# A convolution and LoRA FFN kernel: rows transposed by TensorE and normalised by GpSimd, LoRA B in the FFN phase, packed and filled preparation

## The chip, the cores and the metric

One Trainium2 chip, all 8 cores, one program on each with 1024 of the 8192 rows. No core talks to another. The metric is the device time in microseconds of the slowest core.

## What is computed

Each row of the input has 4096 elements. A layer norm of the row is convolved (causally, along the row) with a kernel K of 4096 taps, which is made from a state-space model with 64 complex states, plus D times the row. The result is normalised again and added to the row. Then comes an FFN step with a base matrix and two LoRA terms, one picked by a gate for each core's rows and one shared:

```
x = x + ln(s4(ln(x)))                       # s4(v) = causal_conv(v, K) + D * v
h = ln(x)
f = h @ kernel + bias + (h @ A_eff.T) @ B_eff.T + (h @ A_s.T) @ B_s.T
x = x + ln(f)
```

A_eff and B_eff are sums over 16 LoRAs (rank 32) weighted by the gate; their shapes are 32 x 4096.

## The kernel before

A core has 8 tiles of 128 rows. Everything is written engine by engine with semaphores, so each engine's order is the order of the code.

**Preparation.** DVE computes a few small vectors of the state-space model (L684 to L765), TensorE builds a 128 x 128 matrix (pm0, L463 to L466) and squares it 17 times (L473, L474, copied by DVE at L803), with products for the input map xo (L485) and the output map gy (L497) between. L503 and L504 make the taps and the carry matrix ob. A DMA that reads the row of taps with overlapping offsets spreads it over the partitions (band, L328), and TensorE and DVE make the Toeplitz block tb of it (L570, L852). Beside it DVE takes the statistics of tile 0 and 1 (bn_piece, L772). Fifteen small inputs come by DMAs of their own (L299 to L314).

**The loop** (i = 0 to 10). For tile i, conv(i) walks over 8 groups of 512 columns: the state of the group (pst, L519 and L523, copied to sst by ACT, L1022) and the convolution within it (pconv, L529 and L534, four banks), which DVE evacuates (L867) and ACT squares (L1027). Then come the statistics, the residual in two halves (L884, squared by ACT at L1037) and the second layer norm, n2b (L1050). The normalised rows have to stand feature by feature: both norms are transposed by DMA on SP's queue (transpose1 L318 from n1b, transpose2 L323 from n2b) into n2fm. The first norm, n1b, is made by ACT (L994) one tile ahead; DVE takes its statistics two tiles ahead (L772), after the residual. From tile 3 on TensorE sends 16 matmuls that nobody reads ahead of conv (L508). FFN column 0 of tile i - 3 (ffn_first, L555) and the LoRA A product of tile i - 1 (L543) follow conv(i) on TensorE. LoRA A is summed with the gate in i = 0 and 1 (L587).

**LoRA B.** Its first 512 columns are summed before the loop (L566), from a load early in the preparation. The rest is loaded near the end of the loop (lbr, L435) and summed after it in seven groups of four matmuls (L610), ahead of the FFN.

**FFN.** Columns 1 to 4 (L626, L633), 512 wide, with weights prefetched by GpSimd's queue (lbuf, L438) as their place comes free; then columns 5 to 7 tile by tile (L653), the last norm and the output.

GpSimd issues casting DMAs only: lora_a, the shared LoRA and the first part of lora_bt, then weights, held back by waits for the DMA transposes.

## Time and profile before

| | us |
|---|---|
| runs | 734.56, 738.41, 820.74 (median 738.41) |
| profiled execution | 733.36 |
| its span (slowest core, core 4) | 731.8 |
| spans of the cores | 717.6 to 731.8 |
| PE, DVE, ACT, POOL busy | 618.0, 252.9, 252.1, 42.8 |

The 820.74 us run is a disturbed one. Times in the views are microseconds from the start of the span of core 4. PE is TensorE, PEld its weight loads, DVE VectorE, ACT ScalarE, POOL GpSimd, SP SyncE. In a timeline a row has its start, its length, the engine and line, what it writes and reads, and in brackets how long the engine had waited and for what. A mean length of a pipelined matmul is longer than its share of the engine.

### The profile page before, as it was taken

What the parts mean: (1) busy time and instruction counts of PE and PEld (TensorE: products, weight loads), DVE (VectorE), ACT (ScalarE), POOL (GpSimd) and SP (SyncE); (2) the same over time, 40 slices, a digit from 0 to 9 for tenths busy, and PEclk for the clock granted to TensorE, in tenths of its full rate; (3) what the DMA queues carried; (4) which work ended last, traced back from release to release, by engine and by line L of the source; (5) the groups of instructions that cost most, each with busy time, mean ns of one, the idle gap of its engine ahead of it and who ended that gap; (6) DMA issues with size and microseconds to landing.
All of it is one profiled execution on the core that took longest, in us unless ns stands there. A gap on an engine that the chain in (4) does not pass through costs nothing.

```text
span 731.8 us, 9536 instructions; the slowest of 8 cores (717.6 to 731.8 us)
## 1 busy us (share of the span) xinstructions
PE 618.0 (84%) x3335; PEld 316.0 (43%) x3335; DVE 252.9 (35%) x614; ACT 252.1 (34%) x461; POOL 42.8 (6%) x82
## 2 busy tenths in 40 slices
PE   0872724559888989599999999999999999999992
PEld 0860423335554544244444444444444444444441
DVE  4473356667767642000030030030030044433343
ACT  1030575578878765020030030030021043333333
POOL 1200100000000000201101100021000000000000
PEclk9975667679998999989999999999999999999997
DMA  6999799988999599898895795579997079999994
GB/s 188 254 155 104 126 215 262 280 239 227 290 264 291 100 227 244 159 178 141 135 219 92 129 209 103 85 162 168 172 200 263 1 219 278 302 294 309 316 333 174
DMA packets 98212, 148.34 MB, mean 203 GB/s; under 512 B 74643, under 2 KB 75604, under 8 KB 93524
## 3 DMA queue, kind: packets, MB, share of 16 engines
q1 hardware_dynamic: 83062, 105.27, 50.6%
q0 software_dynamic: 15104, 42.47, 37.4%
q8 instruction: 27, 0.44, 0.3%
q14 instruction: 19, 0.16, 0.1%
...
## 4 chain that ended last, share of the span: by engine, by line
PE 67%; DMA 8%; ACT 7%; DVE 6%; SPq 4%; issue 4%; another core or an unknown queue 2%; DVEq 0%; ACTq 0%; POOL 0%; POOLq 0%
PE pffn L626 26%; PE pffn L653 23%; PE pffn L633 4%; PE pconv L529 4%; DMA xb<-u 3%; SPq L323 2%; ACT n1b L994 2%; DMA lbr<-lora_bt 2%; DVE bnst L772 2%; ACT n2b L1050 1%; PE psq L473 1%; PE pst L519 1%; DMA n2fm<-n2b 1%; PE pconv L534 1%
## 5 line engine op out<-in xcount | busy, mean ns | idle before, releaser
L626 PE MATMUL pffn<-lbuf,n2fm 128*128 128x512 bf16 x896 | 194.2, 379 | 0.1
L626 PEld LDWEIGHTS pffn<-lbuf,n2fm 128*128 128x128 bf16 x896 | 87.5, 98 | 106.2 <-issue 1.0
L653 PE MATMUL pffn<-w,n2fm 128*128 128x512 bf16 x512 | 113.1, 379 | 0.0
L933 DVE TENSOR_SCALAR_CACHE_REDUCE fst<-pffn 128x512 f32<-128x512 f32 x32 | 22.1, 691 | 221.2 <-PE pffn L637 221.2
L1071 ACT ACTIVATE fjunk<-fst 128x512 bf16<-128x512 f32 x32 | 20.2, 631 | 206.4 <-DVE fst L933 206.4
L653 PEld LDWEIGHTS pffn<-w,n2fm 128*128 128x128 bf16 x512 | 50.0, 98 | 60.5
L867 DVE SCALAR_TENSOR_TENSOR ya<-xb,ds,pconv 128x512 f32<-128x512 f32 x64 | 47.8, 747 | 43.9 <-PE pconv L534 37.9
L555 PE MATMUL pff<-lbuf,n2fm 128*128 128x512 bf16 x256 | 56.6, 379 | 1.7 <-DVE fst L905 1.1
L653 PE MATMUL pffn<-lbuf,n2fm 128*128 128x512 bf16 x256 | 56.6, 379 | 0.0
L529 PE MATMUL pconv<-tb,n2fm 128*128 128x512 bf16 (+3 forms) x256 | 54.5, 343 | 0.0
L1087 ACT ACTIVATE fr<-fr,nbf,rsf 128x1024 f32<-128x1024 f32 x32 | 37.1, 1231 | 43.6 <-DMA fr<-f_scr 41.7
L438 POOL DMA_DIRECT2D lbuf<-wk x48 | 25.5, 532 | 318.6 <-PE pffn L626 185.9
L1027 ACT ACTIVATE tra<-ya 128x512 bf16<-128x512 f32 x64 | 40.3, 630 | 8.7 <-DVE ya L867 7.8
L523 PE MATMUL pst<-sst,a 128*128 128x128 bf16 x48 | 11.7, 244 | 37.1 <-ACT sst L1022 37.1
L772 DVE BATCH_NORM_STATS2 bnst<-xb 128x6 f32<-128x512 f32 x64 | 40.8, 680 | 4.4 <-DMA xb<-u 4.4
L1080 ACT ACTIVATE fjunk<-fr 128x512 bf16<-128x512 f32 x24 | 14.9, 624 | 72.6 <-DVE fr L939 72.6
L555 PEld LDWEIGHTS pff<-lbuf,n2fm 128*128 128x128 bf16 x256 | 24.9, 98 | 31.2 <-issue 2.3
L653 PEld LDWEIGHTS pffn<-lbuf,n2fm 128*128 128x128 bf16 x256 | 25.0, 98 | 30.3
L884 DVE SCALAR_TENSOR_TENSOR xb<-ya,rsy,xb 128x2048 f32<-128x2048 f32 x16 | 37.0, 2346 | 0.2 <-issue 0.2
L519 PE MATMUL pst<-n2fm,rb 128*128 128x128 bf16 x224 | 25.2, 243 | 13.3 <-DMA n2fm<-n1b 12.1
L994 ACT ACTIVATE n1b<-xb,nb,rs 128x4096 bf16<-128x4096 f32 x8 | 30.3, 3791 | 15.4 <-DMA n2fm<-n1b 14.7
L964 DVE TENSOR_TENSOR x1a<-fr,x1a 128x1024 f32<-128x1024 f32 x20 | 23.2, 1220 | 33.3 <-ACT fr L1087 19.6
...
## 6 DMA issues: line engine op xcount, KB each, us to landing
...
```

What stands on the lines that cost most here:

```text
L519: i = t.matmul(out=sslot(sidx), lhsT=rb[:, P * k:P * k + P], rhs=fmcol(NLOC * cc + k, t_i), start=(k == 0), stop=(k == NLOC - 1 and cc == 0))
L529: i = t.matmul(out=pconv[idx % 4][:, P * k:CH], lhsT=fmcol(NLOC * cc + k, t_i), rhs=tb[:, 0:CH - P * k], start=(k == 0), stop=(cc == 0 and ...
L555: i = t.matmul(out=pff[:, :], lhsT=fmcol(f, t_i), rhs=lbuf[:, 512 * f:512 * f + 512], start=(f == 0), stop=False)
L626: i = t.matmul(out=pffn[t2][:, :], lhsT=fmcol(f, t2), rhs=lbuf[:, 512 * f:512 * f + 512], start=(f == 0), stop=False)
L633: i = t.matmul(out=pffn[t2][:, :], lhsT=fmcol(f, t2), rhs=lbuf[:, 512 * f:512 * f + 512], start=False, stop=False)
L653: t.matmul(out=pffn[n % 8][:, :], lhsT=fmcol(f, t2), rhs=wsrc[:, 512 * f:512 * f + 512], start=(f == 0), stop=False)
L772: v.bn_stats(out=bnst[t_i % 2][:, 6 * gg:6 * gg + 6], in_=xb[t_i % 3][:, CH * gg:CH * gg + CH]).then_inc(v_bn, 1)
L867: v.scalar_tensor_tensor(out=ya[:, CH * gg:CH * gg + CH], in0=xbt[:, CH * gg:CH * gg + CH], scalar=ds[:, i:i + 1], op0=OP.mult, in1=pconv[ ...
L884: v.scalar_tensor_tensor(out=xbt[:, hc], in0=ya[:, hc], scalar=rsy[:, i:i + 1], op0=OP.mult, in1=xbt[:, hc], op1=OP.add, accum_out=sh2[:, ...
L994: s.activation(out=n1b[:, :], in_=xb[t_i % 3][:, :], func=AF.Identity, bias=nb1[:, c1], scale=rs1[:, c1]).then_inc(a_n1, 1)
L1027: s.activation(out=tra[:, CH * ((gg - 1) % 4):CH * ((gg - 1) % 4) + CH], in_=ya[:, CH * (gg - 1):CH * gg], func=AF.Square, scale=QS, accum ...
L1087: s.activation(out=fr[:, 1024 * q:1024 * q + 1024], in_=fr[:, 1024 * q:1024 * q + 1024], func=AF.Identity, bias=nbf[:, t2:t2 + 1], scale=r ...
```

## The change

**Rows of the convolution.** GpSimd makes n1b (norm1, new L407), in four quarters of 1024 columns. TensorE transposes it: after group cc of conv(i), transpose_group(i + 1, cc) multiplies four 128 x 128 blocks with the identity into one bank, ptr, and ACT (groups 0, 1, 3, 5, 7) or DVE (2, 4, 6) copies the bank into n2fm. pconv has three banks now, not four. Tile 0 is transposed before the loop with two banks. The scale of tile i + 1 (ln1_finish) stands on DVE ahead of tile i's evacuations, and the statistics of tile 1 come after the transposes of tile 0, those of tile 2 in tile 0's turn. The 16 unread matmuls of L508 are gone, and the DMA transposes of n1b.

**LoRA B.** Columns 0 to 1023 are summed in i = 1. The other six groups are summed inside FFN column 1, after each tile's bank is evacuated, from a load into w6 that is issued behind the weights of column 1. LoRA A's sums move to i = 1 and 2, its first products to i = 3; the loads of w5 are moved.

**Preparation.** Inputs are packed into colpack, rot and eyeb. The shared LoRA A is loaded whole and spread by GpSimd (COPY). The band's DMA is issued by ACT. TensorE gets unread matmuls of 512 columns (keep_busy): 33 ahead of the m0 products, 4 behind them, 2 (or 1) a squaring, 10 ahead of the band's product.

```diff
+WARM_ROWS = 33
+WARM_M0 = 4
+WARM_BAND = 10
+ACT_TR = (0, 1, 3, 5, 7)
+DVE_TR = (2, 4, 6)
+NCV = 3
...
-            t.wait_ge(d_pb, 32)
+            def keep_busy(count):
+                for _k in range(count):
+                    t.matmul(out=pax[:, :], lhsT=tra[:, 3 * CH:3 * CH + P], rhs=tra[:, 3 * CH:4 * CH], start=True, stop=True)
...
+            keep_busy(WARM_ROWS)
             t.wait_ge(v_pro, VP["rows"])
...
+                if i != N_XO + 1:
+                    keep_busy(1 if 7 <= i <= N_XO else 2)
...
+            def transpose_group(t_i, g_i):
+                t.wait_ge(g_n1, 4 * t_i + g_i // 2 + 1)
+                if t_i == 0 and g_i >= 2:
+                    t.wait_ge(*tr_done(0, g_i - 2))
+                if t_i >= 1:
+                    t.wait_ge(*(tr_done(t_i, g_i - 1) if g_i >= 1 else tr_done(t_i - 1, 7 if t_i > 1 else 6)))
+                bank = tr_bank0[g_i % 2] if t_i == 0 else ptr
+                for k in range(NLOC):
+                    i = t.matmul(out=bank[:, P * k:P * k + P], lhsT=n1b[:, 512 * g_i + P * k:512 * g_i + P * k + P],
+                                 rhs=identb, start=True, stop=True)
+                i.then_inc(t_tr, 1)
...
-                if t_i >= 3:
-                    for _k in range(16):
-                        t.matmul(out=pst[0][:, :], lhsT=rb[:, 0:P], rhs=tb[:, :], start=True, stop=True)
-                t.wait_ge(d_tr1, 16 * (t_i + 1))
...
+                    if t_i + 1 < TT:
+                        transpose_group(t_i + 1, cc)
```

GpSimd's norm and one of DVE's and of ACT's changed places:

```diff
+            def norm1(t_i):
+                g.wait_ge(v_l1, L1 * t_i + 4)
+                for q in range(4):
+                    if t_i >= 1:
+                        g.wait_ge(t_tr, NCH * (t_i - 1) + 2 * q + 2)
+                    g.tensor_scalar(out=n1b[:, 1024 * q:1024 * q + 1024], in0=xb[t_i % 3][:, 1024 * q:1024 * q + 1024],
+                                    scalar1=rs1[:, t_i:t_i + 1], scalar2=nb1[:, t_i:t_i + 1],
+                                    op0=OP.mult, op1=OP.add).then_inc(g_n1, 1)
...
+                    if 1 <= i < TT - 1:
+                        ln1_finish(i + 1)
                     v.wait_ge(v_l1, L1 * i + 4)
...
+                        if i + 1 < TT and gg in DVE_TR:
+                            v.wait_ge(t_tr, NCH * (i + 1) + gg + 1)
+                            v.tensor_copy(out=trout(i + 1, gg), in_=ptr[:, :]).then_inc(v_tr, 1)
...
+                        if i + 1 < TT and gg - 1 in ACT_TR:
+                            s.wait_ge(t_tr, NCH * (i + 1) + gg)
+                            s.activation(out=trout(i + 1, gg - 1), in_=ptr[:, :], func=AF.Identity).then_inc(a_tr, 1)
...
-                    if i != 1 and i < TT - 1:
-                        norm1(tn)
```

LoRA B in FFN column 1, and its load behind column 1's weights (kg == 2 * NG):

```diff
+                    if oc == 1 and t2 >= 2:
+                        if t2 == 2:
+                            t.wait_ge(d_lb, 64)
+                        t.wait_ge(v_f, t2 - 1)
+                        for k in range(4):
+                            i = t.matmul(out=pffn[t2 - 2][0:NS, :], lhsT=ghl[:, NS * k:NS * k + NS],
+                                         rhs=w6[:, LB1 * k + 512 * (t2 - 2):LB1 * k + 512 * (t2 - 1)],
+                                         start=(k == 0), stop=(k == 3))
+                        i.then_inc(t_lb, 1)
...
+                    for k in range(4):
+                        g.dma_start(out=w6[:, LB1 * k:LB1 * k + LB1], in_=lora_bt[P * k:P * k + P, LB0:D]).then_inc(d_lb, 16)
```

On TensorE, one group of conv stands so before (pst the state, pconv the convolution; in brackets the semaphores waited for):

```order
L519 MATMUL pst<-n2fm,rb 128x128 [waits a_s]
L519 MATMUL pst<-n2fm,rb 128x128 x3
L523 MATMUL pst<-sst,a 128x128 [waits a_s]
L529 MATMUL pconv<-tb,n2fm 128x512 [waits v_yev]
L529 MATMUL pconv<-tb,n2fm 128x384
L529 MATMUL pconv<-tb,n2fm 128x256
L529 MATMUL pconv<-tb,n2fm 128x128
L534 MATMUL pconv<-ob,sst 128x512
```

and so after, the same group, with the transposes of the next tile's group behind it:

```order
L533 MATMUL pst<-n2fm,rb 128x128 [waits a_tr,a_s]
L533 MATMUL pst<-n2fm,rb 128x128 x3
L537 MATMUL pst<-sst,a 128x128 [waits a_s]
L543 MATMUL pconv<-tb,n2fm 128x512 [waits v_yev]
L543 MATMUL pconv<-tb,n2fm 128x384
L543 MATMUL pconv<-tb,n2fm 128x256
L543 MATMUL pconv<-tb,n2fm 128x128
L548 MATMUL pconv<-ob,sst 128x512
L520 MATMUL ptr<-eyeb_s,n1b 128x128 [waits g_n1,a_tr]
L520 MATMUL ptr<-eyeb_s,n1b 128x128 x3
```

Four matmuls of 128 columns into ptr have come in, and wait for GpSimd's quarter (g_n1) and for the copy of the group before (a_tr or v_tr); everything of the next group stands behind them.

On ACT, n2b of tile 1 and the first groups of tile 2, before (sst the state, tra the squares):

```order
L1050 ACTIVATE n2b<-xb,nb,rs 128x4096 [waits v_l2,d_tr2]
L1014 ACTIVATE sd<-mv,epsc 128x1 [waits v_l1]
L1022 ACTIVATE sst<-pst 128x128 [waits t_s,t_conv] x2
L1027 ACTIVATE tra,ysq<-ya 128x512 [waits v_yev,v_ly]
L1022 ACTIVATE sst<-pst 128x128 [waits t_s,t_conv]
L1027 ACTIVATE tra,ysq<-ya 128x512 [waits v_yev]
```

and after:

```order
L1085 ACTIVATE n2b<-xb,nb,rs 128x4096 [waits v_l2,d_tr2]
L1037 ACTIVATE sd<-mv,epsc 128x1 [waits v_l1]
L1048 ACTIVATE sst<-pst 128x128 [waits t_s,t_conv]
L1042 ACTIVATE n2fm<-ptr 128x512 [waits t_tr]
L1048 ACTIVATE sst<-pst 128x128 [waits t_s,t_conv]
L1053 ACTIVATE tra,ysq<-ya 128x512 [waits v_yev,v_ly]
L1042 ACTIVATE n2fm<-ptr 128x512 [waits t_tr]
L1048 ACTIVATE sst<-pst 128x128 [waits t_s,t_conv]
L1053 ACTIVATE tra,ysq<-ya 128x512 [waits v_yev]
```

The square root of tile 3's statistics (L1037) stands behind n2b, as before; GpSimd's norm of that tile and the first transpose copy (n2fm<-ptr) now depend on it.

On GpSimd, the start of the queue before:

```order
L404 DMA n2fm<-lora_a 128x4096 [waits d_u0]
L404 DMA n2fm<-lora_a 128x4096 x3
L405 DMA astk<-lora_ast 128x32x32
L407 DMA bstk<-lora_bst 32x4096
L409 DMA n2fm<-lora_bt 128x512 x4
L438 DMA lbuf<-wk 128x2048 [waits d_tr1]
L438 DMA lbuf<-wk 128x2048
L438 DMA lbuf<-wk 128x2048 [waits d_tr1]
L438 DMA lbuf<-wk 128x2048 x3
L438 DMA lbuf<-wk 128x2048 [waits d_tr2]
```

and after:

```order
L392 DMA n2fm<-lora_ast 128x1024 [waits d_rot,d_cst]
L393 DMA bstk<-lora_bst 32x4096
L388 DMA n2fm<-lora_a 128x4096 x4
L397 DMA n2fm<-lora_bt 128x1024 x4
L399 COPY astk<-n2fm 128x32x32 [waits d_lsh]
L407 TENSOR_SCALAR n1b<-xb,rs,nb 128x1024 [waits v_l1]
L407 TENSOR_SCALAR n1b<-xb,rs,nb 128x1024 x3
L407 TENSOR_SCALAR n1b<-xb,rs,nb 128x1024 [waits v_l1,t_tr]
L407 TENSOR_SCALAR n1b<-xb,rs,nb 128x1024 [waits t_tr] x3
L439 DMA lbuf<-wk 128x2048 x2
L407 TENSOR_SCALAR n1b<-xb,rs,nb 128x1024 [waits v_l1,t_tr]
```

The four quarters of a tile (TENSOR_SCALAR) stand ahead of each pair of weight blocks, and these are no longer held by the DMA transposes.

## Rows read from the trace of the kernel before

**Rows 1.** Windows by stage: length; busy PE PEld DVE ACT POOL; granted clock; DMA share; GB/s.
```profile
0.00:80.22 80.22, 38.73 (x148) 30.15 (x149) 38.11 (x119) 16.03 (x27) 7.84 (x16) 0.78 1.02 168
80.22:284.20 203.98, 154.77 (x1212) 93.56 (x1213) 130.36 (x305) 150.55 (x268) 4.24 (x8) 0.84 0.94 236
319.15:547.61 228.46, 228.38 (x1058) 103.28 (x1058) 21.68 (x62) 22.29 (x61) 24.93 (x47) 1.00 0.85 151
```

**Rows 2.** Preparation: timelines of DVE and of TensorE, and the squarings' source line.
```profile
8.28 0.15 DVE L674 TENSOR_SCALAR cols<-cols 128x1 f32<-128x1 f32 x1 [5.90 <-ACT cols L973]
40.78 0.42 DVE L803 COPY mp<-psq 128x256 f32<-128x256 f32 x1 [0.27 <-PE psq L474]
62.29 4.84 DVE L772 BATCH_NORM_STATS2 bnst<-xb 128x6 f32<-128x512 f32 x8
...
L473 PE MATMUL psq<-mp x34: 272/421/554, 21.5 to 53.0; 128*128 128x128 f32 x34
...
40.06 0.39 PE L473 MATMUL psq<-mp 128*128 128x128 f32 x2
76.53 1.88 PE L566 MATMUL pst<-n2fm,ghl 128*64 128x512 bf16 x4 [15.81 <-DMA n2fm<-lora_bt]
80.22 0.59 PE L519 MATMUL pst<-n2fm,rb 128*128 128x128 bf16 x4 [1.26 <-DVE tb L852]
```

**Rows 3.** DMA issues: name, KB each, us from issue to landing.
```profile
band<-kz SPq DMA_DIRECT2D x1, 128.0 KB, 14.9
```

**Rows 4.** ACT's timeline over one tile (start us, us), and its line L1050.
```profile
230.38 3.80 ACT L1050 ACTIVATE n2b<-xb,nb,rs 128x4096 bf16<-128x4096 f32 x1 [0.69 <-DVE nb L798]
245.11 0.63 ACT L1027 ACTIVATE tra<-ya 128x512 bf16<-128x512 f32 x1
255.97 3.80 ACT L1050 ACTIVATE n2b<-xb,nb,rs 128x4096 bf16<-128x4096 f32 x1 [0.69 <-DVE nb L798]
...
L1050 ACT ACTIVATE n2b<-xb,nb,rs x8: 3800/3802/3802, 102.7 to 280.3; 128x4096 bf16<-128x4096 f32 x8
```

**Rows 5.** DVE's timeline in the same tile.
```profile
247.27 2.35 DVE L884 SCALAR_TENSOR_TENSOR xb<-ya,rsy,xb 128x2048 f32<-128x2048 f32 x1
```

**Rows 6.** TensorE's timeline in two tiles; L519 and L523 are the state's matmuls.
```profile
86.14 0.22 PE L523 MATMUL pst<-sst,a 128*128 128x128 bf16 x1
87.19 0.22 PE L523 MATMUL pst<-sst,a 128*128 128x128 bf16 x1
232.39 0.38 PE L519 MATMUL pst<-n2fm,rb 128*128 128x128 bf16 x4 [2.08 <-DMA n2fm<-n1b]
236.84 0.31 PE L523 MATMUL pst<-sst,a 128*128 128x128 bf16 x1
238.86 0.31 PE L523 MATMUL pst<-sst,a 128*128 128x128 bf16 x1
```

**Rows 7.** Groups of instructions: copies of 512 columns out of PSUM.
```profile
L846 DVE CAST ob<-psq 128x512 bf16<-128x512 f32 x1 | 0.7, 692 | 4.0 <-PE psq L504 4.0
L1006 ACT ACTIVATE bstk<-pst 64x512 bf16<-64x512 f32 x1 | 0.6, 591 | 0.4 <-PE pst L566 0.4
```

**Rows 8.** The tail: chain, TensorE, GpSimd, landing of L438, DMA rate from 330.
```profile
284.26 9.66 DMA n2fm<-n2b
...
296.76 7.07 PE L555 MATMUL pff<-lbuf,n2fm 128*128 128x512 bf16 x32 [0.63 <-ACT axb L1054]
311.24 3.59 PE L610 MATMUL pst<-lbr,ghl 128*64 128x512 bf16 x8 [7.20 <-DMA lbr<-lora_bt]
...
298.32 0.53 POOL L438 DMA_DIRECT2D lbuf<-wk  x1 [2.81 <-PE pff L555]
...
DMA to landing us min/median/max: 5.8/9.2/31.9
...
330.00:340.00 10.00, 10.00 (x48) 4.58 (x47) 0.00 (x0) 0.00 (x0) 0.53 (x1) 1.00 0.99 166
```

**Rows 9.** TensorE's busy tenths in the page's 40 slices of 18.3 us.
```profile
PE   0872724559888989599999999999999999999992
```

More of the change, by code:

```diff
@@ L545, in lora_a_product, with lora_a_sum @@
                 i.then_inc(t_ax, 1)
+            def lora_a_sum(r):
+                for j in range(8):
+                    ch = 8 * r + j
+                    for k in range(4):
+                        ins = t.matmul(out=lora_bank[r % 2][:, NS * j:NS * j + NS],
+                                       lhsT=lat[:, D * k + P * ch:D * k + P * ch + P],
+                                       rhs=ghl[:, NS * k:NS * k + NS], start=(k == 0), stop=(k == 3))
+                ins.then_inc(t_la, 1)
             def ffn_first(t_i):
@@ L560, in ffn_first @@
                          start=False, stop=True).then_inc(t_f0, 1)
-            t.wait_ge(d_cst, 16 * 4)
-            t.wait_ge(v_g, 8)
-            t.wait_ge(d_lb0, 64)
-            for k in range(4):
-                ins = t.matmul(out=pst[0][0:NS, :], lhsT=ghl[:, NS * k:NS * k + NS], rhs=lb0[:, 512 * k:512 * k + 512],
-                               start=(k == 0), stop=(k == 3))
-            ins.then_inc(t_lb, 1)
+            for g_i in range(NCH):
+                transpose_group(0, g_i)
+            keep_busy(WARM_BAND)
+            t.wait_ge(d_cst, 16)
             t.wait_ge(d_band, 16)
-            t.matmul(out=pxo[:, :], lhsT=antib[:, :], rhs=band[:, :], start=True, stop=True).then_inc(t_tb, 1)
+            t.matmul(out=pxo[:, :], lhsT=antib, rhs=band[:, :], start=True, stop=True).then_inc(t_tb, 1)
             t.wait_ge(a_rb, 1)
@@ L1030, in _ @@
                     s.activation(out=sdy[:, i:i + 1], in_=nvy[:, i:i + 1], func=AF.Sqrt, scale=VS, bias=epsc[:, :]).then_inc(a_sdy, 1)
-                    if i != 1 and i < TT - 1:
-                        norm1(tn)
+                if i == 1:
+                    for r in range(2):
+                        s.wait_ge(t_lb, r + 1)
+                        s.activation(out=bstk[0:NS, 512 * r:512 * r + 512], in_=lora_bank[r][0:NS, :], func=AF.Identity).then_inc(a_lb, 1)
+                if i == 3:
+                    for ta in range(2):
+                        evict_ax(ta)
                 if i < TT:
@@ L1072, in _ @@
                                  accum_out=fsq[:, 16 * t2 + 8 + oc:16 * t2 + 9 + oc]).then_inc(a_sqf, 1)
+                    if oc == 1 and t2 >= 2:
+                        s.wait_ge(t_lb, t2 + 1)
+                        s.activation(out=bstk[0:NS, 512 * t2:512 * t2 + 512], in_=pffn[t2 - 2][0:NS, :],
+                                     func=AF.Identity).then_inc(a_lb, 1)
             s.wait_ge(a_sqf, (NF - 1) * TT)
```

327 lines of the change are left out of this document (146 added, 181 removed).

## Prediction

> **What bounds the kernel now.** I read the stages first, by windows [rows 1]: preparation up to 80.2 us, the loop of convolution tiles 80.2 to 284.2, a tail to 319.2, then the FFN columns and the last stage. From 319 to 547.6 TensorE is busy for 228.4 of 228.5 us (1058 matmuls, 0.216 each), and in the last stage nothing is changed, so only work added to it can change that part. The other 319 us are waits: TensorE is busy for 39 of 80 us in the preparation and 155 of 204 in the loop, and DVE and ACT are also below 0.75 of the loop.
>
> Then the timelines of DVE and TensorE in the preparation [rows 2]: DVE's row of small operations (first one at 8.28, after 5.90 us of waiting for ACT, which waits for the last of the small DMAs), 17 squarings (two products each, 21.5 to 53.0, so 1.9 us a step), two wide products, and from 60.7 to 76.53 TensorE waits 15.81 us for the first part of LoRA B. The band's DMA, 14.9 us to landing [rows 3], ends at about the same time. The convolution starts at 80.22.
>
> In the loop I read one tile on ACT and DVE [rows 4, 5]. Call T the end of an n2b (230.38 + 3.80 = 234.2). The last square of the tile ends at 245.8 (T + 11.6), DVE's residual starts at 247.27 (1.4 later), the next n2b ends at 259.8 (12.5 after that). It is one serial chain; eight n2b from 102.7 to 280.3 give 25.4 us a tile. On TensorE [rows 6] the pitch of the groups of 512 columns is 2.02 us at the slow level (236.84 to 238.86) and 1.05 at the fast one (86.14 to 87.19): half speed (1.2 GHz) and full (2.4 GHz). The granted clock over the loop is 0.84 [rows 1], a mix of the two.
>
> The profiled execution took 733.4 us, its span 731.8, so 1.6 lie around it. The median of the runs shown is 738.4 and their fastest 734.6; the sum is made against 733.4.
>
> **Preparation.** Packed inputs: the wait of 5.90 us ends with the first DMA and not the eighth; I take 4.2 off (to about 4.0, since ACT's table load and first activation end at 2.8 anyway). The rows for m0 are then ready at 14. The 33 filler matmuls ahead of them take 33 x 0.43 = 14.2 us at the slow level or 7.1 at the fast; with 5 us slow (in tile 0 the groups became twice as fast by 86.14, 5.9 us after the start [rows 6]) they end at 14.6 and squaring 0 starts at about 17.2 (21.5 before).
> At the fast level a squaring has 0.72 us from its start (40.06) to DVE's copy (40.78) and 0.57 from there to the next, as at the slow level: 1.3 us. TensorE's own work in it is 0.44 + 0.3 + two fillers of 0.216 = 1.2, so the filler fits. Fourteen steps near 1.35, and 5.5 us for the three widest, where xo is waited for: 24.5, against 33 by the old pitch. The last wide products end at 45.1 (60.7 before).
> Then the 15.81 us wait is gone, and what is late next is DVE, not a DMA. Eight groups of tile 0 are transposed and copied from two banks, each bank 1.1 us a turn (0.22 of matmuls, a copy of 0.59 on ACT or 0.69 on DVE [rows 7], latency): 4.6 us. Behind them DVE now has all eight statistics of tile 1 (4.84 us, as at 62.29), the aggregate and scale (1.7) and tb (0.7). The band has 11 us to land in that time; if it took its old 14.9 it would cost 4. Convolution starts at 57.2, 23 us earlier. Bounds: 53 (shorter steps) to 79 (the filler does not raise the level, below).
>
> **The loop.** ACT loses the 3.8 us n1b, but that ran beside DVE's residual: squaring of half 0 would begin 0.8 us earlier and the second ends only 0.4 earlier, since it waits for DVE's second half. So 12.5 becomes 12.1. What the change adds is in the first part of the tile:
> - The gate. DVE's scale of tile i+1 now stands ahead of the first evacuation of tile i, and needs ACT's square root, which stands behind n2b: ready at T + 1.15. Then GpSimd normalises a quarter (X us), and TensorE can transpose group 0 at T + 1.3 + X. Before, group 1 could go on at T + 0.4. Behind that wait on TensorE's queue stand all other groups.
> - X: no GpSimd arithmetic is in the trace. Below, 0.95 us (a quarter of ACT's 3.80 [rows 4]); above, 2.35, the time of DVE's residual for 2048 elements [rows 5]; I take 1.2, DVE's time for 1024, the nearest row. X counts once a tile while it is under about 3 us, because a quarter serves two groups.
> - The level. TensorE will have been idle for some 8 us before each tile (it ends ffn_first and the LoRA product at about T + 24 of 30); after only 2.08 idle us, ahead of 232.39, the tile's groups at 236.84 and 238.86 still ran slowly [rows 6]. The 16 fillers of the old loop, 3.6 us, are gone. So two groups run at the slow level: 2.02 + 0.43 for four transposes = 2.45 each, the third 1.7.
> - The bank. There is one transpose bank, and it must be copied out before the next four transposes. At the fast level TensorE needs 1.05 + 0.22 = 1.27 a group. Laid out by hand with ACT's order (copy, state, square: 0.52 + 0.17 + 0.72) and DVE's (evacuation 0.76, copy 0.61), groups 3 to 7 come 1.27, 1.78, 1.27, 1.74 us apart: 6.05 for four, against 4.2.
> Sum: group 0 at T + 2.5, group 3 at T + 9.1, group 7 at T + 15.1, last square at T + 17.0. A tile is 17.0 + 1.4 + 12.1 = 30.5 us. That holds for tiles 0 to 6; LoRA's sums and the two products ahead of tile 0's FFN add 2 in all. Tile 7 has nothing to transpose and keeps its 24.3. T of tile 0 is 56.2, so the last n2b ends at 56.2 + 213.5 + 2 + 24.3 = 296.0, against 284.1 before: of the 23 us, 12 more than all are spent. Unloading DMA gains nothing more here: x of tile i+2 is issued at T + 1 and needed at about T + 24.
> By rows, an ACT norm and a DVE residual bound X. The Trainium skill (GPSIMD Engine Reference, section 3.1) has a two-input tensor_tensor of 2048 fp32 at 4497 ns on GpSimd and 2293 on DVE. An estimate from that page is 2.25 us for 1024; the trace agrees for DVE (2.35 for 2048) and shows nothing for GpSimd. By it each tile would be 1.05 longer and the sum 747 and not 740; the sum stays with the rows.
>
> **Tail and FFN.** The last n2 transposes land in 9.66; without the LoRA B load beside them I take 1.2 off. Then product and FFN column of tile 7 as before. The wait of 7.20 us for lbr and the 28 matmuls (311.24 to 319.15, 7.9) go: 15.1 [rows 8]. What is late next: the first weight block of column 1 is issued 1.6 us into tile 7's FFN column (298.32 against 296.76), lands in 9.2 (5.8 to 31.9), and TensorE is free after 7.3: 3 us of wait (0 to 6), and 2.5 for a restart at the slow level. The 24 matmuls of LoRA B in column 1 are on TensorE's path: 24 x 0.216 = 5.2. Their 3.1 MB go behind 4.2 MB of weights; at 166 GB/s, the rate of full DMA engines from 330 to 340 [rows 8], they land some 44 us after the issue, with some 55 to go: no wait taken, up to 5 if not. Sum: -1.2 - 15.1 + 3 + 2.5 + 5.2 = -5.6.
> Total: +12.0 - 5.6 = +6.4 on the span: 738.2, and 739.8 with what lies around it. That is 0.9% over 733.4, under the 2% or so that a measurement of this kernel can tell from no change.
>
> **Rivals.**
> A. TensorE stays at the fast level through the tiles. For: transposes and copies give it work between groups. Against: the tile at 232 became slow after 2.1 idle us. Price: 2.8 us in each of seven tiles, 3 in tile 7, 2.5 at the FFN's start: 740 - 25 = 715.
> B. GpSimd is the bound. From X = 3.1 on the last quarter (T + 1.15 + 4X) comes after group 6 wants it (T + 13.4). At X = 4 each tile is 3.9 us longer: 767. For: it is an engine with no such work in this trace, and f32 to bf16. Against: both rows near it are at 1.2 or less. Between 1.2 and 3.1 it costs X - 1.2 a tile, 748 at 2.35.
> C. The other side, slower: the filler does not raise the level in the squarings. For: TensorE was busy for 0.8 to 0.9 of the slice from 18 to 37 us [rows 9] and did not get faster. Then a step is the old 1.9, of which some 0.3 are free, plus what of two fillers of 0.43 does not fit: 2.4, the rows wait for the filler until 19, and the convolution starts at 79: 740 + 22 = 762. It decides from the point where the fillers at the slow level no longer fit beside DVE's copy.
> D. The tiles cost less than laid out (each group at 1.3, X at 0.95, the tail without a stall): 740 - 9 - 2 - 5 = 724.
>
> **Chances.** Forecast 0.40, its own range 727 to 752; A 0.18; B 0.12; C 0.15; D 0.15. A is faster by over 2%, and of D a half at least; B and C are slower. With the edges of the forecast: faster 0.27, same 0.43, slower 0.30. The range leaves out the ends of A, B and C.
>
> **What would show it.** Convolution starting near 57, with DVE's bn and tb last ahead of it. n2b every 30.5 us for tiles 1 to 6; GpSimd's quarter near 1.2; TensorE's wait for g_n1 at group 0 and a half clock after it. The first matmul of column 1 some 5 us after tile 7's FFN column. Wrong it would be if the n2b came every 27 or less, if the clock in the loop stood above 0.9, or if the squarings took over 1.6 us a step.

## The result and the profile of the changed kernel

The changed kernel takes 762.7 us (median of four runs, 756.3 to 764.6) against 736.8 for the kernel before (four runs). The ratio is 1.033 with a 95% interval of 1.028 to 1.038: slower. The forecast was 740. Some executions are disturbed (one die at a lower clock, and slower): ratios and intervals leave them out, and medians are of all runs, but for h5_four_four, where half the runs were disturbed and the median is that of the others. The profiled execution took 760.9 us, its span is 759.4 (core 5), and the spans of its cores lie between 741.3 and 759.4, so they are spread wider than before (717.6 to 731.8).

I take the span apart at the three marks of the forecast, and beside it for a kernel of the experiments, e2_swap, in which only the order of two DMAs on SP is changed back (its slowest core, core 0):

| stretch | forecast | changed kernel | e2_swap |
|---|---|---|---|
| start to the end of the first n2b | 86.7 | 87.3 | 90.0 |
| to the end of the last n2b | 209.3 | 231.3 | 211.6 |
| to the first matmul of column 1 | 24.3 | 19.8 | 20.2 |
| to the end | 417.9 | 421.0 | 424.7 |
| span | 738.2 | 759.4 | 746.5 |

The span was missed by 21.2 us. The second line has 22.0 of them; the other three nearly cancel. An n2b ends 3.80 us after its start. First the preparation, in TensorE's timeline of the changed kernel (start us, length, line, what is written and read, in brackets the idle time ahead and what ended it):

```profile
5.18 8.65 PE L459 MATMUL pax<-tra 128*128 128x512 bf16 x33
16.25 0.46 PE L478 MATMUL psq<-mp 128*128 128x128 f32 x2 [0.36 <-DVE mp L696]
44.80 1.13 PE L511 MATMUL psq<-xo,gy 128*128 128x512 f32 x2
57.51 0.59 PE L593 MATMUL pxo<-band,eyeb_s 128*128 128x512 bf16 x1 [4.84 <-DMA band<-kz]
59.25 0.58 PE L533 MATMUL pst<-n2fm,rb 128*128 128x128 bf16 x4 [1.16 <-DVE tb L877]
```

The old marks [rows 2] come earlier: squaring 0 at 16.25 (21.5 before), the last wide product ends at 45.9 (60.7), the 15.81 us wait for LoRA B is gone, the convolution starts at 59.25 (80.22). The preparation gave back 21 us, in place of 23.

Then the loop. These are rows of ACT's timeline, the n2b of tiles 0 to 4, 6 and 7:

```profile
83.52 3.80 ACT L1085 ACTIVATE n2b<-xb,nb,rs 128x4096 bf16<-128x4096 f32 x1 [0.64 <-DVE nb L824]
119.82 3.80 ACT L1085 ACTIVATE n2b<-xb,nb,rs 128x4096 bf16<-128x4096 f32 x1 [5.29 <-DMA n2fm<-n2b]
154.94 3.80 ACT L1085 ACTIVATE n2b<-xb,nb,rs 128x4096 bf16<-128x4096 f32 x1 [4.18 <-DMA n2fm<-n2b]
197.89 3.80 ACT L1085 ACTIVATE n2b<-xb,nb,rs 128x4096 bf16<-128x4096 f32 x1 [0.69 <-DVE nb L824]
228.86 3.80 ACT L1085 ACTIVATE n2b<-xb,nb,rs 128x4096 bf16<-128x4096 f32 x1 [0.69 <-DVE nb L824]
...
290.35 3.80 ACT L1085 ACTIVATE n2b<-xb,nb,rs 128x4096 bf16<-128x4096 f32 x1 [0.69 <-DVE nb L824]
314.83 3.80 ACT L1085 ACTIVATE n2b<-xb,nb,rs 128x4096 bf16<-128x4096 f32 x1 [0.69 <-DVE nb L824]
```

Tiles 1 to 6 are longer than before, where a tile took 25.4 on average [rows 4]. They fall into two kinds: tiles 4 to 6 take 31.0, 30.7 and 30.8, and tile 7 takes 24.5, as forecast (30.5 and 24.3). Tiles 1 to 3 take 36.3, 35.1 and 43.0. The brackets name what held the first two of them: n2b waits for the DMA transpose of the n2b before it. SP's queue shows that transpose (the length is the time in which SP's queue issued it):

```profile
87.41 0.33 SPq L333 DMA_DIRECT2D xb<-u  x1
87.90 22.45 SPq L321 DMA_TRANSPOSE n2fm<-n2b  x1
125.11 27.05 SPq L321 DMA_TRANSPOSE n2fm<-n2b  x1
160.24 27.84 SPq L321 DMA_TRANSPOSE n2fm<-n2b  x1
202.26 10.98 SPq L321 DMA_TRANSPOSE n2fm<-n2b  x1
263.53 4.99 SPq L321 DMA_TRANSPOSE n2fm<-n2b  x1
```

Three kinds again: over 22 us in tiles 0 to 2, 11 in the next two (10.98 and 10.61), 5 in the last three. The queue's time is not yet the landing. From issue to landing the first three took 31.8, 29.7 and 31.4 us on this core, and n2b of the next tile stands some 26 us behind the issue where nothing holds it: only what goes beyond that costs time. GpSimd's timeline shows what runs beside the first three:

```profile
88.36 4.72 POOL L407 TENSOR_SCALAR n1b<-xb,rs,nb 128x1024 bf16<-128x1024 f32 x4 [24.79 <-DVE ds L811]
93.03 1.13 POOL L439 DMA_DIRECT2D lbuf<-wk  x2
129.33 1.13 POOL L439 DMA_DIRECT2D lbuf<-wk  x2
164.45 1.12 POOL L439 DMA_DIRECT2D lbuf<-wk  x2
```

Each time two weight blocks (float32 in memory, bf16 in lbuf) are issued 4 to 5 us after the transpose, and the load of x stands just ahead of it (87.41). Where only the x load is beside it, it takes 11 us, and where there is neither (no x is left to load from 263 on), 5. In the kernel before the same line took 5.75 to 10.3 us:

```profile
L323 SPq DMA_TRANSPOSE n2fm<-n2b x8: 5754/6370/10289, 107.6 to 284.3; - x8
```

The windows of tiles 1 to 4 and of column 1 on say the same of DMA (length; busy PE, PEld, DVE, ACT, POOL; granted clock; DMA share; GB/s):

```profile
87.00:124.00 37.00, 16.88 (x177) 11.59 (x177) 21.11 (x48) 20.02 (x41) 5.80 (x6) 0.73 1.14 171
124.00:159.00 35.00, 14.37 (x169) 10.38 (x169) 20.84 (x47) 18.30 (x36) 5.80 (x6) 0.70 1.12 181
159.00:202.00 43.00, 27.35 (x234) 18.02 (x234) 19.58 (x45) 19.49 (x42) 5.79 (x6) 0.82 1.01 154
202.00:233.00 31.00, 21.69 (x170) 13.58 (x170) 19.67 (x45) 19.19 (x41) 4.72 (x4) 0.83 0.60 179
338.00:760.00 422.00, 405.92 (x1872) 182.21 (x1872) 82.73 (x186) 82.77 (x160) 27.70 (x53) 0.99 0.89 201
```

The DMA engines are full in tiles 1 to 3 and move no more than the half-idle ones of tile 4 (154 to 181 GB/s against 179). The loop of the kernel before moved 236 [rows 1].

Tile 3 has no wait for a transpose, and is the longest. Here the weights and the transpose (160 to 188) lie beside LoRA's products. TensorE stops 7.15 us in the middle of one, with nothing in the trace that it waited for. ACT's squares stand behind the evacuation of that product, and DVE's statistics behind the FFN product that follows. TensorE first, then DVE:

```profile
175.54 1.28 PE L559 MATMUL pax<-n2fm,astk 128*96 128x128 bf16 x20
183.97 1.44 PE L559 MATMUL pax<-n2fm,astk 128*96 128x128 bf16 x12 [7.15 <-issue]
```
```profile
194.52 0.69 DVE L930 TENSOR_SCALAR_CACHE_REDUCE fst<-pff 128x512 f32<-128x512 f32 x1 [13.36 <-PE pff L585]
```

Core 7 has the same stop (6.87 us), core 0 waits 4.2 us for weight blocks in the same place, and shorter stops of this kind (3.6 to 5.3 us) stand in tile 1 of cores 1, 5 and 7. Core 3 has none of it: its tiles 1 to 3 take 31.9, 31.4 and 32.8 us, and its column 1 starts at 319.94, where the forecast had 320.4. Yet its transposes were slow too: 24.7, 23.6 and 20.9 us of the queue, 27.5, 25.6 and 24.4 to landing. They stayed near the 26 us that a tile leaves them, and its n2b waited for 1.0 and 1.1 us. On all eight cores the three transposes took 20.1 to 38.0 us to landing; what differs is how far they went beyond the spare time.

Last, the tail and column 1. The wait for lbr and its 28 matmuls [rows 8] are gone, and column 1 starts 1.1 us after TensorE could have:

```profile
330.09 7.07 PE L581 MATMUL pff<-lbuf,n2fm 128*128 128x512 bf16 x32 [0.62 <-ACT axb L1016]
338.45 26.92 PE L643 MATMUL pffn<-lbuf,n2fm 128*128 128x512 bf16 x124 [1.08 <-DMA lbuf<-wk]
```

### The profile page after: what moved, and what is told of

Its sections match the earlier page's. It is cut to its first block, busy times and chain, and to the rows that moved or that the text cites. A ratio compares the mean times of both kernels' runs of the same rounds, so it can differ in the third digit from the quotient of the medians.

```text
span 759.4 us, 10379 instructions; the slowest of 8 cores (741.3 to 759.4 us)
## 1 busy us (share of the span) xinstructions
PE 625.5 (82%) x3587; PEld 319.7 (42%) x3587; DVE 269.4 (35%) x640; ACT 244.2 (32%) x492; POOL 80.6 (11%) x115
## 4 chain that ended last, share of the span: by engine, by line
PE 51%; DMA 20%; DVE 12%; issue 7%; ACT 4%; SPq 3%; POOL 1%; DVEq 0%; ACTq 0%; POOLq 0%
PE pffn L643 25%; DMA fr<-f_scr 10%; PE pffn L679 5%; PE pff L581 4%; DMA n2fm<-n2b 4%; PE pffn L650 4%; SPq L321 3%; DVE x1a L989 3%; PE pconv L543 3%; DMA x_scr<-xb 2%; DVE xb L909 2%; PE pax L459 2%; DVE x1b L989 2%; DVE bnst L798 2%; DMA band<-kz 2%
## 5 line engine op out<-in xcount | busy, mean ns | idle before, releaser
L520 PE MATMUL ptr<-eyeb_s,n1b 128*128 128x128 bf16 x240 | 26.1, 238 | 83.1 <-POOL n1b L407 72.8
L1100 ACT ACTIVATE fjunk<-fst 128x512 bf16<-128x512 f32 x32 | 20.2, 631 | 210.1 <-DVE fst L958 210.1
L581 PE MATMUL pff<-lbuf,n2fm 128*128 128x512 bf16 x256 | 58.4, 387 | 1.7 <-DVE fst L930 1.1
L407 POOL TENSOR_SCALAR n1b<-xb,rs,nb 128x1024 bf16<-128x1024 f32 x32 | 37.8, 1190 | 201.8 <-DVE ds L811 201.8
L520 PEld LDWEIGHTS ptr<-eyeb_s,n1b 128*128 128x128 bf16 x240 | 18.4, 106 | 96.6 <-issue 94.8
L679 PEld LDWEIGHTS pffn<-lbuf,n2fm 128*128 128x128 bf16 x256 | 25.0, 98 | 30.3
L1070 ACT ACTIVATE tra<-xb 128x2048 bf16<-128x2048 f32 x16 | 30.6, 1910 | 21.7 <-DVE xb L909 21.6
## 6 DMA issues: line engine op xcount, KB each, us to landing
fr<-f_scr SPq DMA_DIRECT2D x8, 1280.0 KB, 11.7
w<-wk POOLq DMA_DIRECT2D x16, 512.0 KB, 15.8
```

Source lines behind the costliest of these rows:

```text
L407: g.tensor_scalar(out=n1b[:, 1024 * q:1024 * q + 1024], in0=xb[t_i % 3][:, 1024 * q:1024 * q + 1024], scalar1=rs1[:, t_i:t_i + 1], scalar2 ...
L520: i = t.matmul(out=bank[:, P * k:P * k + P], lhsT=n1b[:, 512 * g_i + P * k:512 * g_i + P * k + P], rhs=identb, start=True, stop=True)
L581: i = t.matmul(out=pff[:, :], lhsT=fmcol(f, t_i), rhs=lbuf[:, 512 * f:512 * f + 512], start=(f == 0), stop=False)
L679: t.matmul(out=pffn[n % 8][:, :], lhsT=fmcol(f, t2), rhs=wsrc[:, 512 * f:512 * f + 512], start=(f == 0), stop=False)
```

## The experiments

The theory from these rows: the DMA transposes of n2 suffer from the casting weight loads, which the change lets run beside them. It does so in two places. GpSimd no longer waits for transposes ahead of the blocks of column 0, and SP issues the load of x ahead of the transpose and not behind it. The first rival is that the load of x alone does it, the second that LoRA's own work makes the tiles long.

**e1_hold.** GpSimd holds the weights:

```
 if kg < NG and j % 2 == 0:
     norm1(j // 2 + 1)
+    if j >= 2:
+        g.wait_ge(d_tr2, 16 * (j // 2))
```

> The changed kernel, but GpSimd issues the weight blocks of column 0 (two after each of norms 2, 3, 4) only when the n2 transposes of the tile before have landed. Theory (casting weight DMAs beside a DMA transpose make it 22 to 28 us instead of 5 to 11): the transposes of tiles 0, 1, 2 take at most 12 us of SP's queue, ACT's waits for them (5.3 and 4.2) go, tiles 1 and 2 come down from 36.3 and 35.1 to 31, and the whole is 10 to 20 us shorter than the changed kernel's 761: 741 to 751. Rival 1 (the x load, issued just ahead of the transposes, is what stretches them): transposes stay over 18 us, total 755 to 761. Rival 2 (the long tiles are LoRA's own work on TensorE and ACT in tile 3, whatever DMA does): tile 3 stays at 40 or more, total over 752.

Measured 748.4 us, ratio to the kernel before 1.016 (1.012 to 1.021). Transposes of tiles 0 to 2 take 11.1, 11.2 and 13.2 us of the queue on core 5, no n2b waits for one, and tiles 1 and 2 are at 31.3 and 31.0. The first of them:

```profile
90.15 11.11 SPq L321 DMA_TRANSPOSE n2fm<-n2b  x1
```

So the load of x alone does not make the long transposes, as rival 1 had it. Tile 3 is down to 35.3 from 43.0, with no stop of TensorE, but with a wait of 2.1 us for weights that now come later.

**e2_swap.** On SP, transpose2(i - 1) stands ahead of the load of x of tile i + 2.

```
 for i in range(TT + 3):
+    if 1 <= i <= TT:
+        transpose2(i - 1)
     if 1 <= i < TT - 2:
         ...
-    if 1 <= i <= TT:
-        transpose2(i - 1)
```

> The changed kernel, but SP issues the n2 transposes of a tile ahead of the load of x (as the kernel before did) and not behind it. Theory (the weights beside them): transposes of tiles 0 to 2 stay at 16 us or more, those of tiles 3 and 4 fall from 10.9 to about 5 and gain nothing, as nobody waits for them; x arrives later by the length of the transposes; total 752 to 765. Rival 1 (the x load is the cause): all transposes fall to 5 to 8 us, tiles 1 to 3 come to 31, total 738 to 745.

Measured 749.7 us, ratio 1.020 (1.015 to 1.025). The theory was wrong for this run: every transpose fell to 5 us, which is what rival 1 had for the transposes. The total lies between its 745 and the theory's 752. SP's queue and GpSimd's on core 5 show why (two rows each):

```profile
89.75 5.06 SPq L321 DMA_TRANSPOSE n2fm<-n2b  x1
94.97 0.44 SPq L335 DMA_DIRECT2D xb<-u  x1
```
```profile
90.63 4.72 POOL L407 TENSOR_SCALAR n1b<-xb,rs,nb 128x1024 bf16<-128x1024 f32 x4 [25.35 <-DVE ds L811]
95.30 1.13 POOL L439 DMA_DIRECT2D lbuf<-wk  x2
```

The weights still are not held, but they follow GpSimd's 4.72 us of normalising, and a transpose that runs alone has left the queue at 94.81, 0.5 us before they are issued at 95.30. (In the changed kernel it started at 87.90 and the weights were issued at 93.03: 5.1 us later, but it then needed 11.) So it takes two steps to get to 22 us: the load of x ahead makes a transpose of 5 us one of 11, and then the weights catch it in the middle. Taking away either step is enough. It is also a narrow margin. No run here has weights of the same bytes that are not cast, so whether the casting matters, or only the amount, is not shown.

**e3_both.** Both edits.

> Both edits at once: weights held until the transposes have landed, and transposes issued ahead of the x load. Every theory in which a DMA beside the transposes is the cause: all transposes about 5 to 6 us, no wait of ACT for them, tiles 1 and 2 at 30.7, total 738 to 745, at or under the better of the two single edits. Rival 2 (LoRA's work in tile 3): tile 3 is still 8 or more longer than tile 4, and the total is no lower than 748.

Measured 750.8 us, ratio 1.022 (1.015 to 1.029), transposes 4.8 to 4.9 us. It is not better than one edit alone; the three intervals overlap, and the 738 to 745 that every DMA theory had was missed. Tile 3 is at 33.0 where tile 4 is at 30.5: 2.5 us for LoRA's work, so rival 2 has 2.5 us and not 12.

**e4_before_unheld.** The other way round: the kernel before without GpSimd's waits for d_tr1 (twice) and d_tr2 ahead of the blocks of column 0.

> The kernel before, without GpSimd's three waits for transposes ahead of the weight blocks of column 0 (all eight blocks are issued at once behind LoRA B, near 23 us). Theory: the first transpose of n1 and the LoRA B and A loads are then beside 4.2 MB of casting weights; the transpose takes over 20 us in place of 11.6 and the preparation becomes longer: 745 to 765 against 737. Rival (transposes do not mind casting loads): the same transposes of 8 to 12 us, and 732 to 742.

Measured 748.6 us, ratio 1.017 (1.013 to 1.022). The n1 transpose of tile 1 now takes 24.5 to 28.0 us of the queue on the eight cores (6.7 to 8.5 before), and TensorE waits 11.5 to 14.0 us for it ahead of conv(1), where the kernel before had no such wait. SP, then TensorE, on core 4:

```profile
69.86 28.01 SPq L318 DMA_TRANSPOSE n2fm<-n1b  x1
```
```profile
100.23 0.59 PE L513 MATMUL pst<-n2fm,rb 128*128 128x128 bf16 x4 [12.94 <-DMA n2fm<-n1b]
```

The first one, at 47, stayed at 12.4; I take it that the weight blocks were still behind LoRA's loads. No load of x stands ahead of the slow one here, so loads on GpSimd's queue do this without it. The loss is this one stop and not longer tiles: from the first n2b to the last the cores take 170.9 to 179.4 us (173.7 to 179.2 before). It is also not the whole of it. On core 2, the slowest, the convolution starts 10.3 us later as well, since TensorE waits 23.5 us for the first part of LoRA B and not 14.2; on core 4 it starts 4.1 earlier, and that core's span is no longer than before (730.7 against 731.8). So the three holds together were worth 12 us in the kernel before, by keeping the weights away from a transpose and from LoRA B's load.

That settles 9 to 12 of the 24 to 26 us (the ratio falls from 1.033 to 1.016 or 1.020). The rest should be the tile's new first part. The next four runs ask for its terms, all on the base of e2_swap.

**e5_nofill.** Without the preparation's filler matmuls (WARM_ROWS and WARM_M0 are 0, and no keep_busy behind a squaring).

> The changed kernel with the transposes ahead of the x load (as e2_swap, 749.7 us), and without the filler matmuls of the preparation (33 ahead of the rows, 4 ahead of m0, one or two behind each squaring). Theory (the filler raises TensorE's level in the squarings): a squaring step is 1.9 us again and not 1.36, the granted clock of the first 45 us falls from 0.97 to under 0.8, the convolution starts 7 to 12 us later than 61, near 70, and the total is 756 to 762. Rival C of the prediction (the filler raises nothing and the packing and the moved LoRA B made the whole gain): convolution starts at 59 to 62, total 746 to 752.

Measured 752.8 us, ratio 1.024 (1.020 to 1.028). The convolution starts at 66.4 to 68.3 us on the eight cores, 7 later than in e2_swap. The total is 3 us over e2_swap by the medians (8 by the two profiled spans), less than expected, and the two intervals overlap: the 7 us are shown in the preparation and not in the total. A squaring in TensorE's timeline, first e5_nofill, then e2_swap, both core 5:

```profile
26.32 0.76 PE L478 MATMUL psq<-mp 128*128 128x128 f32 x2
26.88 0.63 PE L479 MATMUL psq<-mp 128*128 128x128 f32 x2
...
28.19 0.76 PE L478 MATMUL psq<-mp 128*128 128x128 f32 x2
```
```profile
26.28 0.46 PE L478 MATMUL psq<-mp 128*128 128x128 f32 x2
26.58 0.39 PE L479 MATMUL psq<-mp 128*128 128x128 f32 x2
...
27.64 0.46 PE L478 MATMUL psq<-mp 128*128 128x128 f32 x2
```

The step is 1.87 us without filler and 1.36 with it, so the filler raised the speed, and rival C of the prediction is refuted. What I expected of the clock column was wrong: it says 1.00 in both kernels from 20 to 30 us, although the products of one last 0.63 and those of the other 0.39.

**e6_pool2.** GpSimd computes each quarter of n1 twice.

```
 g.tensor_scalar(out=n1b[...], in0=xb[...], ...).then_inc(g_dup, 1)
+g.wait_ge(g_dup, 4 * t_i + q + 1)
+g.tensor_scalar(out=n1b[...], in0=xb[...], ...).then_inc(g_n1, 1)
```

> As e2_swap (749.7 us), with GpSimd's work doubled: each quarter of n1 is computed twice, so X is about 2.45 us and not 1.2. Theory (a quarter serves two groups, so X counts once a tile): the first transpose of a tile starts at T + 4.0 and not T + 2.7, the later ones do not wait for GpSimd, a tile is 31.8 to 32.0 us and not 30.6, the convolution starts 1.3 later, and the total is 7 x 1.25 + 1.3 = 10 more: 758 to 761. Rival B (GpSimd is the bound, each quarter counts): 4 x 1.25 a tile, 35.6 a tile, total over 780. Rival (GpSimd's time is hidden): under 753.

Measured 759.6 us, ratio 1.032 (1.027 to 1.037). With 2.54 us for a quarter the tiles 1 to 6 of core 5 take 33.1, 32.3, 35.2, 31.7, 31.2 and 32.2, on average 1.4 more than those of e2_swap (31.5, 31.1, 33.0, 30.4, 30.6, 30.9). Adding 1.35 us a quarter adds 1.4 a tile: X counts once and not four times, as the forecast had it for an X under 3.1. What happens above 3.1, where rival B begins, this run does not reach.

**e8_level.** Fillers on TensorE ahead of the first transposes in tiles 1 to 6:

```
+if 1 <= t_i < TT - 1 and cc == 0:
+    t.wait_ge(*tr_done(t_i, 7))
+    for sem_, n_ in ((a_sd2, 10), (a_n2, 5)):
+        t.wait_ge(sem_, t_i)
+        for _k in range(n_):
+            t.matmul(out=ptr[:, :], lhsT=identb, rhs=tb[:, :], start=True, stop=True)
 if t_i + 1 < TT:
     transpose_group(t_i + 1, cc)
```

> As e2_swap (749.7 us), with filler matmuls of 512 columns on TensorE ahead of the first transposes in tiles 1 to 6: ten once ACT has the root for n2, five more when n2b has ended. Theory (the half clock after the idle stretch costs 2.8 us a tile): groups 0 to 2 come 1.3 to 1.8 us apart and not 2.4, a tile is 27.8 to 28.8, total 735 to 742. Rival (the level does not rise in so short a stretch, or TensorE's level is not what sets the pitch): the groups stay 2.4 apart, tiles 30.5 to 31.5, total 748 to 756.

Measured 741.4 us, ratio 1.007 (1.005 to 1.010), 8 us under e2_swap. On core 5 the first transposes of the tile at 179 start as these rows show, 1.7 and 1.26 us apart and not 2.4, and that tile takes 28.8 us:

```profile
181.90 0.59 PE L520 MATMUL ptr<-eyeb_s,n1b 128*128 128x128 bf16 x4 [0.20 <-POOL n1b L407]
183.60 0.39 PE L520 MATMUL ptr<-eyeb_s,n1b 128*128 128x128 bf16 x4
184.86 0.39 PE L520 MATMUL ptr<-eyeb_s,n1b 128*128 128x128 bf16 x4
```

On core 2 the same tile's transposes waited 0.82 us for GpSimd behind the last filler, its groups came 2.41 us apart again, and it took 30.8. Tiles 1 and 2 are at 29.3 to 29.6 on all cores, against 30.9 to 31.6 in e2_swap. So the slow level is worth 2 us a tile where it is avoided, and these fillers avoid it in some tiles only.

**h1_dma_tr.** The preparation and tail of the changed kernel, but the rows of tiles 1 to 7 go by DMA again. In short (LoRA A's products 0 and 1 also move ahead of tile 3's second group, and ln1_finish behind DVE's second evacuation):

```
 SP:      transpose2(i - 1); load of x; 
+         transpose1(i + 1)            # n1b of GpSimd, DMA transpose
 GpSimd:  norm1(j // 2 + 1)
+         g.wait_ge(d_tr1, 16 * (j // 2 + 1))
          two weight blocks
 TensorE: conv(t_i) group by group
-         transpose_group(t_i + 1, cc)
+         four conv banks (ptr is the fourth)
```

> The preparation and the tail of the changed kernel, but the rows of tiles 1 to 7 are transposed by DMA again (GpSimd still normalises them, four conv banks, LoRA A's two products inside tile 3, transposes ahead of the x load, weight blocks of column 0 held until both transposes have landed). Theory (transposition on TensorE, with its gate, its slow level and its one bank, is what makes a tile 30.6 and not 25.4): n2b every 25 to 26 us, the last one ends near 262, column 1 starts near 283, total 700 to 712. Rival 1 (the preparation moved work into the tiles, so they stay over 29 whatever transposes): total over 735. Rival 2 (the DMA transposes of n1 collide with x and the weights now that all starts earlier): transposes over 12 us, tiles of 27 to 29, total 715 to 730.

Measured 731.3 us, ratio 0.993 (0.990 to 0.997), where the theory had 700 to 712. Its tiles are right but for two: on the eight cores tile 1 and tiles 4 to 7 are at 24.3 to 26.8, tile 2 takes 25.3 to 31.1, and tile 3 takes 43 to 52. In e2_swap tiles 1 and 4 to 6 took 30.3 to 31.6, so these tiles are some 5 to 6 us shorter with the rows transposed by DMA and four conv banks. The long tile 3 is my own hold: blocks 6 and 7 were issued in tile 3 and were needed in it. GpSimd and TensorE of core 4:

```profile
171.35 1.13 POOL L453 DMA_DIRECT2D lbuf<-wk  x2 [16.84 <-DMA n2fm<-n1b]
```
```profile
182.43 1.86 PE L600 MATMUL pff<-lbuf,n2fm 128*128 128x512 bf16 x4 [23.03 <-DMA lbuf<-wk]
```

**h2_weights.** Four blocks behind norm 1, two behind norm 2, two behind norm 3, each time when that tile's n1 transpose has landed.

```
-if kg < NG and j % 2 == 0:
-    norm1(j // 2 + 1)
-    g.wait_ge(d_tr1, 16 * (j // 2 + 1))
+if kg in (0, 4, 6):
+    t_n = (0, 4, 6).index(kg) + 1
+    norm1(t_n)
+    g.wait_ge(d_tr1, 16 * t_n)
```

> As h1_dma_tr (731.3 us), but the weight blocks of column 0 are issued earlier: four behind the first transpose by DMA (near 70 us, where DMA is idle), two behind the second, two behind the third, in place of two behind each of four. In h1_dma_tr TensorE waited 23 us in tile 3 for block 6, and the load of x of tile 4 came 4.6 us late behind transposes of 13.9 us beside weights. Theory (with both gone nothing of the preparation's gain is lost in the loop): tile 2 comes to 25 to 26 us, tile 3 to 26 to 28, the last n2b starts near 258, column 1 near 282, total 702 to 710, ratio to before 0.955 to 0.965. Rival (something else fills the 20 us, such as LoRA's products or the transposes beside x loads at 10 us): tile 3 over 32, total over 714.

Measured 722.7 us, ratio 0.979 (0.973 to 0.985), over the 702 to 710 of the theory. Core 3 runs nearly as it says (tiles 1 to 3 of 26.5, 26.8 and 27.4, column 1 at 282.9, span 702.2). Core 6, the slowest, has 30.1, 32.8 and 31.6, since the x of the tile after next comes late, queued at 131.34 behind a transpose of 14.8 us beside weights:

```profile
116.36 14.82 SPq L320 DMA_TRANSPOSE n2fm<-n2b  x1
```
```profile
142.47 1.29 DVE L814 BATCH_NORM_STATS2 bnst<-xb 128x6 f32<-128x512 f32 x2 [6.98 <-DMA xb<-u]
```

**h3_weights_fill.** As h2_weights, with six fillers behind the residual and ten behind ACT's root, into a free conv bank, ahead of tiles 1 to 7.

> As h2_weights, with sixteen filler matmuls on TensorE in the idle stretch ahead of each of tiles 1 to 7 (six when the residual is done, ten once ACT has the root for n2), ended before n2b ends. Theory (the first three groups of a tile run at half clock after that idle stretch; e8_level took 1.2 us a tile off in the other loop): the pitch of groups 1 to 3 falls from 2.0 toward 1.05 in part, 1 to 2 us a tile, total 7 to 14 under h2_weights. Rival (with DMA transposes the chain of DVE and ACT hides the level): within 3 us of h2_weights.

Measured 718.8 us, ratio 0.974 (0.969 to 0.978): the fastest kernel of the study, faster than both. It is 4 us under h2_weights, less than the 7 expected at least, and the intervals of the two overlap, so the fillers' gain in the total is not shown here. On core 6 tiles 5 and 6 take 23.0 us; here is the window of tile 5, with a granted clock of 1.00 where the loop before had 0.84 [rows 1]:

```profile
202.00:225.00 23.00, 20.34 (x153) 12.07 (x155) 17.86 (x43) 16.37 (x35) 4.74 (x4) 1.00 1.01 287
```

**h4_five_three and h5_four_four.** Two more orders of the eight blocks on top of h3_weights_fill: five behind norm 1 without a wait and three behind norm 2; or four behind the first n1 transpose and four behind norm 2 without a wait.

> As h3_weights_fill (718.8 us), but all weight blocks of column 0 are out of the way by the end of tile 0: five behind norm 1 without waiting for any transpose (near 63 us), three behind norm 2 (near 95). In h3_weights_fill the transposes of tiles 0 to 2 took 12 to 16 us beside weights, and the load of x, queued behind them, ended 4.6 to 7 us late: tiles 1 to 3 took 30 to 31 us, tiles 4 to 6 23 to 25. Theory (transposes of n2 beside weights are what is left of the loss): transposes of n2 of tiles 1 and 2 fall to 5 or 6 us, tiles 2 and 3 to 24 to 27, column 1 starts 8 to 12 us earlier, total 704 to 712. Price that could spoil it: the first n1 transpose beside five blocks takes 20 us or more and tile 1 begins late, up to 5 us. Rival (tiles 1 to 3 are long for LoRA's sums and products): over 716.

> The same, split otherwise: four blocks behind the first n1 transpose (near 70 us), four behind norm 2 (near 95). Theory: the first n1 transpose keeps its 5 us, the second one (beside four blocks) takes 20 us or more and ends near 118, so the convolution of tile 2, due near 112, begins up to 5 us late and the x of tile 3 late as well; later transposes of n2 are at 5 to 6 us; total 706 to 716. Rival: over 716.

Measured 720.6 us, ratio 0.980 (0.976 to 0.983), and 734.1 us, ratio 0.997 (0.994 to 1.000): both miss their expectation. h4_five_three got n2 transposes of 5 to 7 us from the third one on, but paid with the first two n1 transposes (20.7 and 15.8 us on core 3), so tiles 1 and 2 took 31.8 and 31.5 there. In h5_four_four one transpose beside four blocks and a load of x took 28.7 us, and TensorE stood for it (SP, then TensorE, core 1):

```profile
96.12 28.70 SPq L330 DMA_TRANSPOSE n2fm<-n1b  x1
```
```profile
127.83 0.58 PE L548 MATMUL pst<-n2fm,rb 128*128 128x128 bf16 x4 [29.70 <-DMA n2fm<-n1b]
```

I had put that price at 5 us. Eight blocks have to pass while a transpose is due every 12 us, and none of the three orders is free.

## Why the prediction was right and where it was wrong

The forecast, no change to speak of at 740 us, did not come: 762.7 lies above its range of 727 to 752. It is near what rivals B and C had as their price (767 and 762), by chance: neither of them is the cause.

**Preparation: right, 2 us short.** The convolution starts at 59.25, forecast 57.2. Fillers ended at 13.8 (14.6), squaring 0 came at 16.25 (17.2), the wide products ended at 45.9 (45.1). The statistics and scale of tile 1 on DVE end at 57.5 (56.2). The forecast had them last, with 11 us for the band to land; it took 11.7, landed in the same moment, and the band's product waits for it in the view above (57.51). The filler's part was shown by e5_nofill: 7 us of the 21.

**The tile's first part: right.** GpSimd's quarter is 1.19 us (1.2 was taken). The estimate of 2.25 us from the Trainium skill (GPSIMD Engine Reference, section 3.1, for an operation with two inputs) would have made the sum 747; the trace does not agree with it for this operation, which has one input and a bf16 output.

In the tile whose n2b ended at T = 232.66 group 0 starts at T + 2.6, the next ones are 2.41, 2.42 and 1.77 us apart:

```profile
235.29 0.59 PE L520 MATMUL ptr<-eyeb_s,n1b 128*128 128x128 bf16 x4 [7.95 <-POOL n1b L407]
237.70 0.63 PE L520 MATMUL ptr<-eyeb_s,n1b 128*128 128x128 bf16 x4
240.12 0.39 PE L520 MATMUL ptr<-eyeb_s,n1b 128*128 128x128 bf16 x4
241.89 0.38 PE L520 MATMUL ptr<-eyeb_s,n1b 128*128 128x128 bf16 x4 [0.35 <-DVE n2fm L898]
```

The last square ends at T + 17.0, as laid out, and the tile takes 30.7 (30.5). e6_pool2 and e8_level each moved one term of that sum (GpSimd's X, the slow level); the first gave its price, the second a part of it.

**"That holds for tiles 0 to 6": wrong, and this is the failed step.** The sum had 209.3 us from the first n2b to the last, and it was 231.3. I had seen in the order of the instructions that the weight blocks are no longer held by transposes, and put no price on it. The line "Unloading DMA gains nothing more here" took the DMA side of the loop for an unused gain, and did not ask whether what is left gets in its own way. What could have been read ahead: in the kernel before three waits of GpSimd held the weights. Two of them waited for the n1 transposes, which are gone, and the third, for an n2 transpose, went with them. What the runs showed in place of six equal tiles, on core 5: n2b waits 5.3 and 4.2 us in tiles 1 and 2 for transposes that landed after 31.8 and 29.7 us, and tile 3 is 12.0 us longer than tile 4, with a stop of TensorE of 7.15 us in it. e1_hold and e2_swap bring the stretch to 211 to 215 us, and e4_before_unheld shows a transpose slowed by the same loads, and TensorE waiting for it, in the kernel before.

**LoRA's "2 in all": right in size when undisturbed.** Tile 3 is 2.5 us longer than tile 4 in e2_swap and e3_both. In the changed kernel it was 12.0 longer on core 5, and 9 to 12 on the other cores with the stop or with the longest wait for weights. Against the forecast's 30.5 and 2, tile 3 of core 5 makes 10.5 of the 22.0 us missed in this stretch. The stops vanish with e1_hold and with e2_swap, the waits for weights with e2_swap. That the stop of 7 us is late instructions behind full DMA queues would be a guess: no run took it apart, and its cause stays open.

**Tail: the gain was 4.5 us larger.** From the last n2b to column 1 it is 19.8 us, forecast 24.3. The wait for the first block was 1.1 (3 taken), and the restart at the slow level (2.5) did not happen: the 124 matmuls of column 1 from 338.45 on take 26.92 us, 0.217 each, the fast pitch.

**Column 1: 3 us short.** The 24 matmuls of LoRA B took 6.3 us (5.2); 1.7 came after TensorE's last matmul, in the last loads and stores. No wait for LoRA B's load, as forecast.

**The rivals.** A: the granted clock was 0.70 to 0.83 in tiles 1 to 4, so TensorE was not fast throughout; e8_level gained 8 of A's 25 us. B: refuted by 1.19 us. C: refuted by the step of 1.36 us and the start at 59.25, and e5_nofill shows what the filler gives. D: the tiles were not cheaper.

What stands, then, by the two profiled executions (+27.6 us of span): 21.0 gained in the preparation; 1.8 lost in tile 0; 53.7 lost in tiles 1 to 7 (177.6 us before, 231.3 now), of which 34.0 are there without the collision too (211.6 in e2_swap; 5 to 6 us a tile, as the rows by DMA in h1_dma_tr show) and 19.7 go with the order of the two DMAs on this core, the stop of TensorE among them; 15.2 gained up to column 1; 8.3 lost behind it. h3_weights_fill keeps both gains and drops most of the largest loss: 187.0 us from its first n2b to its last on core 6.
